# A two-layer graph network block: buffers for the P parts, order of the loads, place of the bias, masks and clearing

**Trace summary.** How to read it: one execution, slowest core, us unless ns; L and a number is a source line. 1 busy time by engine, 2 the same in 40 slices (tenths; PEclk the granted TensorE clock), 3 DMA queues, 4 the chain that set the end, 5 groups by cost and what they waited for, 6 DMA issues and landing times. The chain is left out here.

```text
span 4455.1 us, 95051 instructions
## 1 busy us (share of the span) xinstructions
PE 3263.5 (73%) x18290; PEld 2692.8 (60%) x18290; DVE 2678.9 (60%) x10867; ACT 1480.6 (33%) x4321; POOL 3238.9 (73%) x3426
## 2 busy tenths in 40 slices
PE   4788888888667777777767777777776777777766
PEld 3555566566446666666656666666665666666655
DVE  3677777877766666666654444444443555555555
ACT  3666666767432222222221211111111222222221
POOL 3777777777657777777767777777776777777775
PEclk8788877878778888788877777777776777777787
DMA  4333333333232222222222222222222222222222
GB/s 119 98 97 96 97 96 97 100 95 100 61 75 69 69 69 69 70 70 69 70 60 64 66 66 65 65 65 65 65 65 58 73 72 72 72 72 72 72 72 60
DMA packets 367560, 337.10 MB, mean 76 GB/s; under 512 B 165873, under 2 KB 299925, under 8 KB 367510
## 3 DMA queue, kind: packets, MB, share of 16 engines
q0 software_dynamic: 106496, 218.32, 19.1%
q1 hardware_dynamic: 257770, 115.05, 9.9%
q10 hardware_dynamic: 3244, 3.20, 0.3%
HBM read 303.71 MB, written 32.45 MB: 75 GB/s over the span
## 5 line engine op out<-in xcount | busy, mean ns | idle before, releaser
L740 POOL DMA_INDIRECT rows<-h_tab,idx_stage x2496 | 2367.6, 949 | 814.7 <-issue 688.9
L1228 PE MATMUL bank<-arena,rows 128*128 128x128 f32 x4992 | 1107.0, 336 | 867.5 <-DMA rows<-h_tab,idx_stage 808.7
L1228 PEld LDWEIGHTS bank<-arena,rows 128*128 128x128 f32 x4992 | 799.5, 218 | 1128.8 <-DMA rows<-h_tab,idx_stage 991.6
L1250 PE MATMUL bank<-arena,w_all 128*128 128x128 f32 x4992 | 1015.3, 389 | 2.5 <-ACT arena L1290 2.5
L740 POOL DMA_INDIRECT rows<-q_tab,idx_stage x832 | 799.7, 961 | 259.9 <-issue 230.8
L1250 PEld LDWEIGHTS bank<-arena,w_all 128*128 128x128 f32 x4992 | 972.9, 299 | 6.1 <-ACT arena L1290 3.1
L750 ACT CAST idx_stage<-src_c 128x4 int32 (+1 forms) x848 | 161.0, 191 | 2402.2 <-PE bank L1228 2305.0
L1396 DVE TENSOR_TENSOR acc<-acc,bank 128x16 f32 x2496 | 430.4, 172 | 655.5 <-PE bank L1250 380.4
L1377 DVE TENSOR_SCALAR arena<-iota_row,arena 128x128 f32<-128x128 f32 x1664 | 483.1, 370 | 15.2
L1290 ACT COPY arena<-bank 128x512 f32<-128x512 f32 x624 | 360.8, 578 | 0.0
L840 PE MATMUL bank<-ident,rows 128*128 128x128 f32 x832 | 208.0, 326 | 158.9 <-DMA rows<-q_tab,idx_stage 155.3
(11 more groups left out here) (200 smaller groups left out, 3948.1 us busy)
## 6 DMA issues: line engine op xcount, KB each, us to landing
rows<-h_tab,idx_stage POOLq DMA_INDIRECT x2496
arena<-reset_tab SPq DMA_DIRECT2D x104, 256.0 KB
arena<-h_tab SPq DMA_DIRECT2D x416, 64.0 KB
h_tab<-arena SPq DMA_DIRECT2D x209, 64.0 KB, 2.0
p_ring<-p_tab SPq DMA_DIRECT2D x832, 12.0 KB
rows<-q_tab,idx_stage POOLq DMA_INDIRECT x832
arena<-fac_tab SPq DMA_DIRECT2D x832, 0.8 KB
arena<-rel_tab SPq DMA_DIRECT2D x208, 48.0 KB
```

Of the source, the lines that this page charges most:

```text
L740: pool.indirect_dma_start(rows[:, t, :], None, table, bass.IndirectOffsetOnAxis(ap=idx_stage[:, t:t + 1], axis=0)).then_inc(row_landed[t], 16)
L1228: last = nc.tensor.matmul(banks[c][:, t * P:(t + 1) * P], rows[:, slot * GROUP + t, :], onehot[:, c, t, :], start=(t == 0), stop=True, ski ...
L1250: last = nc.tensor.matmul(banks[4 + q][:, 0:2 * GROUP * WINDOW].rearrange("p (t n) -> p t n", n=WINDOW), w_here[:, r * P:(r + 1) * P], z_s ...
```

**Timings so far.**

| measure | value |
|---|---|
| median of three runs | 4456.65 us (4452.01 to 4456.98) |
| profiled execution, its own time | 4456.81 us |
| its span in the trace | 4455.1 us |
| TensorE matmul busy | 3263.5 us, 73% |
| GpSimd busy | 3238.9 us, 73% |
| VectorE busy | 2678.9 us, 60% |
| ScalarE busy | 1480.6 us, 33% |
| mean granted TensorE clock | 0.777 of full speed |
| DMA | 337.10 MB, mean 76 GB/s |

**Reference program.**

```python
feat = concatenate([x[dst], x[src] - x[dst]], -1)
m = mish(feat @ W1 + b1) @ W2 + b2
agg = segment_max(m, dst, num_segments=N)
agg = where(isneginf(agg), 0.0, agg)                 # nodes without an edge
y = (agg - mean(agg, 0)) * rsqrt(var(agg, 0) + eps) * gamma + beta
x1 = layernorm(x + y)
h = x1
for W, root, b in layers:                            # three of them
    msg = (h @ W[edge_type])[src] / count(edge_type, dst)
    h = res + relu(segment_sum(msg, dst) + h @ root + b)      # res = x1 @ res_w + res_b
out = layernorm(x1 + h)
```

**Modification.** Setup: `p_parts` gets four buffers in place of two, and so does the remainder `left`; `q_rows` and the two further buffers of `left` move to `rows`. The source list is issued first from ScalarE's queue, the later pieces of `x` go on SyncE's queue behind the lists, the casts of two lists go from ScalarE to GpSimd, and the facts of the order are taken two chunks later. Sweeps: VectorE stages the first 16 index columns in one operation, and the last tiles gather only real edges (10 in tile 830, none in tile 831). Edge sweep: the merge adds b2, and the weights of the convolutions are loaded in its steps 4 to 6. Normalisation: GpSimd's mask goes, the mask and the product are one VectorE operation without b2; odd chunks of `y_t` are made by GpSimd; ScalarE clears `acc2`. Convolutions: layer 0 adds into `acc2`, and ScalarE clears the next layer's sums at the start of the first two sweeps, where VectorE cleared `acc` at the start of layer 1 and GpSimd both arrays before layer 0.

```diff
-        p_parts = scratch[:, 0:SPLIT * CHUNK].bitcast(BF16).rearrange("p (k t c d) -> p k t c d", k=2, t=GROUP, c=SPLIT)
+        p_parts = w_all[:, 0:2 * SPLIT * CHUNK].bitcast(BF16).rearrange("p (k t c d) -> p k t c d", k=4, t=GROUP, c=SPLIT)
+        q_rows = rows[:, 0:2 * GROUP, :].rearrange("p (k t) d -> p k t d", k=2)
+        left_more = rows[:, 2 * GROUP:4 * GROUP, :].rearrange("p (k t) d -> p k t d", k=2)
...
+                load_edges(sp, 0)
...
+                load_x(sp, 1)
+                load_edges(sp, 2)
...
+                    load_x(sp, 2)
+                    load_x(sp, 3)
...
+                pool.wait_ge(ints_landed[1], 48)
+                pool.tensor_copy(src_f, src_i).then_inc(cast_ready, 1)
+                pool.wait_ge(ints_landed[2], 48)
+                pool.tensor_copy(type_f, type_i).then_inc(cast_ready, 1)
...
-                for i, (a, b) in enumerate(PIECES):
-                    act.dma_start(x_all[:, a:b, :], x[a * P:b * P, :].rearrange("(t p) d -> p t d", p=P)
-                                  ).then_inc(x_landed[i], 16)
...
-                act.wait_ge(ints_landed[1], 48)
-                nc.scalar.copy(src_f, src_i).then_inc(cast_ready, 1)
-                act.wait_ge(ints_landed[2], 48)
-                nc.scalar.copy(type_f, type_i).then_inc(cast_ready, 1)
+                load_x(act, 0)
+                load_edges(act, 1)
+                nc.scalar.preload_act_table_set("natural_log_exp_and_others")
...
-                        if c >= 2:
-                            act.wait_ge(p_stored[k], 16 * (c // 2))
-                        nc.scalar.copy(p_parts[:, k, 0:n, 0, :], left[:, k, 0:n, :]).then_inc(p0_made, 1)
+                        if c >= 4:
+                            act.wait_ge(p_stored[c % 4], 16 * (c // 4))
+                        nc.scalar.copy(p_parts[:, c % 4, 0:n, 0, :], left_of(c)).then_inc(p0_made, 1)
...
+                        n = edges_of(i * SLOTS * GROUP + t) if isinstance(i, int) else P
+                        if n:
+                            pool.indirect_dma_start(rows[0:n, t, :], None, table,
...
+        def stage_first(dve):
+
+            nc.vector.tensor_copy(idx_stage[:, :], src_c[:, 0:SLOTS * GROUP]).then_inc(idx_ready, SLOTS)
...
+                        if isinstance(s, int) and SLOTS <= s < SLOTS + LAYERS:
+
+                            n = s - SLOTS
+                            sp.dma_start(w_all[:, n * R * P:(n + 1) * R * P].rearrange("p (r n) -> p r n", n=P),
+                                         conv_w[n].rearrange("r d n -> d r n")).then_inc(landed, 16)
...
-                                nc.vector.tensor_tensor(acc[:, bass.ds(w, WINDOW)], acc[:, bass.ds(w, WINDOW)],
-                                                        banks[6 + c][:, t * WINDOW:(t + 1) * WINDOW], ALU.max).then_inc(merged, 1)
+                                nc.vector.scalar_tensor_tensor(out=acc[:, bass.ds(w, WINDOW)], in0=banks[6 + c][:, t * WINDOW:(t + 1) * WINDOW],
+                                                               scalar=cols[:, 0:1], in1=acc[:, bass.ds(w, WINDOW)],
+                                                               op0=ALU.add, op1=ALU.max).then_inc(merged, 1)
...
-                    dve.wait_ge(stood, s + 1)
-                    link(nc.vector.scalar_tensor_tensor(out=here, in0=here, scalar=cols[:, 0:1], in1=nodes_ok[:, s % 3, :],
-                                                        op0=ALU.add, op1=ALU.mult))
+                    link(nc.vector.scalar_tensor_tensor(out=here, in0=here, scalar=-BIG / 2, in1=here,
+                                                        op0=ALU.is_gt, op1=ALU.mult))
...
+                nc.scalar.activation(acc2[:, :], ident[:, None, :].to_broadcast([P, NP // P, P]), ACT.Copy, scale=0.0)
...
+                for c in range(1, CHUNKS, 2):
...
+                    pool.tensor_scalar(y_t[:, c % 3, 0:width(c)], acc[:, c * CHUNK:c * CHUNK + width(c)], norm[:, 0:1],
+                                       norm[:, 1:2], ALU.mult, ALU.add).then_inc(y_ready[1], 1)
...
-                    for k in range(SLOTS):
-                        stage_indices(act, k, k)
+                    if not final:
+                        nc.scalar.activation(next_sums[:, :], ident[:, None, :].to_broadcast([P, NP // P, P]), ACT.Copy, scale=0.0)
...
-                    if layer == 1:
-                        nc.vector.memset(acc[:, :], 0.0)
+                    stage_first(dve)
```

More of the change, by code:

```diff
@@ L82, in build_gnn @@
     TILES = GROUPS * GROUP
+    FULL_TILES = -(-E // P)
     BLOCKS = -(-(TILES + GROUP * SLOTS) // P)
@@ L225, in build_gnn @@
         q_stored = [sem(f"q_stored{k}") for k in range(2)]
-        p_stored = [sem(f"p_stored{k}") for k in range(2)]
+        p_stored = [sem(f"p_stored{k}") for k in range(4)]
         w1_landed, b1_landed, lo_row_landed, pads_ready, consts_ready, tail_ready = (sem(n) for n in (
@@ L233, in build_gnn @@
         table_turned, table_copied, facts_turned = (sem(n) for n in ("table_turned", "table_copied", "facts_turned"))
+        y_ready = [sem(f"y_ready{k}") for k in range(2)]
         chunk_stored = [sem(f"chunk_stored{k}") for k in range(3)]
@@ L288, in build_gnn, with left_of, load_edges, load_x @@
         PIECES = [(0, GROUP), (GROUP, 4 * GROUP), (4 * GROUP, 8 * GROUP), (8 * GROUP, TILES_X)]
+        def left_of(c):
+            n = width(c) // P
+            return (left, left_more)[c // 2 % 2][:, c % 2, 0:n, :]
         def piece_of(c):
             return next(i for i, (a, b) in enumerate(PIECES) if c * GROUP < b) if c * GROUP < TILES_X else len(PIECES)
+        def load_edges(engine, i):
+            table, edges = ((dst_i, dst), (src_i, src), (type_i, edge_type))[i]
+            engine.dma_start(table[:, 0:WHOLE, :],
+                             edges[0:WHOLE * P * P].rearrange("(a q e) -> q a e", q=P, e=P)).then_inc(ints_landed[i], 16)
+            engine.wait_ge(pads_ready, 1)
+            engine.dma_start(table[0:FULL - WHOLE * P, WHOLE, :],
+                             edges[WHOLE * P * P:FULL * P].rearrange("(q e) -> q e", e=P)).then_inc(ints_landed[i], 16)
+            engine.dma_start(table[FULL - WHOLE * P:FULL - WHOLE * P + 1, WHOLE, 0:TAIL],
+                             edges[FULL * P:E].rearrange("(a e) -> a e", a=1)).then_inc(ints_landed[i], 16)
+        def load_x(engine, i):
+            a, b = PIECES[i]
+            engine.dma_start(x_all[:, a:b, :], x[a * P:b * P, :].rearrange("(t p) d -> p t d", p=P)).then_inc(x_landed[i], 16)
         with nc.Block() as block:
@@ new lines, in _ @@
+                sp.dma_start(w_pq[:, P:2 * P], w1[D:2 * D, :]).then_inc(w1_landed, 16)
+                sp.dma_start(w1a[:, :], w1[0:D, :]).then_inc(w1_landed, 16)
+                sp.dma_start(b1_rows[:, :], b1.rearrange("(a n) -> a n", a=1).to_broadcast([P, P])).then_inc(b1_landed, 16)
+                load_x(sp, 1)
+                load_edges(sp, 2)
+                sp.wait_ge(consts_ready, 1)
+                sp.dma_start(span_tab[COLS:COLS + 2 * GROUP].rearrange("(a n) -> a n", a=1), past_end[:, :]).then_inc(span_stored, 16)
@@ L310, in _ @@
+                sp.wait_ge(span_ready, 1)
                 with nc.allow_non_contiguous_dma("one value per tile, rows of 256 bytes"):
-                    sp.wait_ge(consts_ready, 1)
-                    sp.dma_start(span_tab[COLS:COLS + 2 * GROUP].rearrange("(a n) -> a n", a=1), past_end[:, :]).then_inc(span_stored, 16)
-                    sp.wait_ge(span_ready, 1)
                     sp.dma_start(span_tab[0:COLS].rearrange("(a q) -> q a", q=P), lo_c).then_inc(span_stored, 16)
+                    load_x(sp, 2)
+                    load_x(sp, 3)
+                    sp.wait_ge(tail_ready, 1)
+                    sp.dma_start(x_all[0:N - TILES_X * P, TILES_X, :], x[TILES_X * P:N, :]).then_inc(x_landed[len(PIECES)], 16)
@@ L340, in _ @@
                     sp.wait_ge(q_stored[k], 16 * ((CHUNKS + 1 - k) // 2))
-                    sp.wait_ge(p_stored[k], 16 * ((CHUNKS + 1 - k) // 2))
+                for k in range(4):
+                    sp.wait_ge(p_stored[k], 16 * ((CHUNKS + 3 - k) // 4))
             @block.gpsimd
@@ L369, in third_part @@
                 def third_part(c):
-                    k, n = c % 2, width(c) // P
+                    n = width(c) // P
                     pool.wait_ge(p1_made, c + 1)
-                    pool.tensor_tensor(p_parts[:, k, 0:n, 2, :], left[:, k, 0:n, :], p_parts[:, k, 0:n, 1, :],
+                    pool.tensor_tensor(p_parts[:, c % 4, 0:n, 2, :], left_of(c), p_parts[:, c % 4, 0:n, 1, :],
                                        ALU.subtract).then_inc(p2_made, 1)
@@ L376, in third_part @@
                     pool.memset(cnt[:, c * CHUNK:c * CHUNK + n * P], 0.0)
-                for c in range(2):
+                for c in range(5):
                     third_part(c)
@@ L393, in _ @@
                 pool.tensor_scalar(pair[:, 2:3], breach, 0.0, None, ALU.is_gt).then_inc(order_known, 1)
```

(96 more changed lines are left out.)

21 lines of the change are left out of this document (6 added, 15 removed).

**Predicted.** The prediction placed the gain mostly at stage edges left exposed by barriers, with the sweeps' repeating steps nearly unchanged. Setup 20, normalisation 10, sweeps 6 and clearing 2, less 2 for the merge, gave 36 us: 4420 us, between 4400 and 4441.

**Outcome.** Change in run time: -0.84%.

| | before | after |
|---|---|---|
| median | 4454.80 us (4 runs, 4452.01 to 4456.98) | 4417.06 us (4 runs, 4413.52 to 4422.16) |
| ratio, 95% interval | 1 | 0.9916 (0.9899 to 0.9934) |
| span of the profiled execution | 4455.1 us | 4411.9 us |
| VectorE busy | 2678.9 us | 2693.7 us |
| GpSimd busy | 3238.9 us | 3213.3 us |

What follows compares the result with a forecast made beforehand.

Steps and rivals of the forecast that it cites:

- Setup, 20 us forecast: Before the edge sweep: ending the wait for stores of P and starting earlier together save 20 us.
- ScalarE's wait for the store of P: Setup: four buffers end this 24.6 us wait; half, 12 us, counted because chunks still need 2.6 us of matmuls.
- the earlier start: Setup: starting without ScalarE's casts saves 8 us, since the load order gives part back to later pieces of x.
- Normalisation, 10 us forecast: Normalisation block: cheaper masked parts, no wait for the first mask and shared y_t save about 10 us, all on the path.
- four products at 1 us less: Normalisation: four masked parts on VectorE, 2.49 us beside GpSimd and 1.50 us alone, each take 1 us less.
- 3.9 us for the first mask: Normalisation: VectorE no longer waits for GpSimd's first mask, saving 3.9 us (19.28/5).
- something for y_t: Normalisation: sharing y_t between two engines saves an unsized part of the about 10 us.
- Sweeps, 6 us forecast: Four sweeps: one gather fewer, one short and earlier indices save about 1.5 us in each, 6 us.
- 2 us for layer 1's clearing: Start of layer 1: losing VectorE's clearing saves an estimated 2 us.
- Merge, a few ns more: Edge sweep: three-operand merge, 832 times, costs a few ns more, mostly hidden; 2 us allowed with the weights' loads.
- the way to the other side: Edge sweep: merge costs 60 ns more and VectorE's order sets pace, adding 50 us, about 4470 us; slower given 0.06.

**Why the prediction held, point by point.**

**The main cause.** The change gained 37.7 us (4454.8 to 4417.1 us), almost all of it where barriers expose a stage: the setup ends 20 to 22 us earlier (first gather of the edge sweep at 90.8 us, or 91.8 and 93.3 in two runs with the same setup, against 113.0), and the normalisation block is 9 to 10 us shorter (62.6 to 64.0 us, against 72.8). One gather fewer in each of four sweeps, at 1.25 us each, gives most of the rest. The forecast was 36 us, so 4420 us.

**Setup, 20 us forecast.** The setup writes two tables, P and Q, in 13 chunks. The step was that ScalarE's wait for the store of P, 24.6 us in all, would end with four buffers and be worth half, 12 us, and the earlier start 8 us. With two buffers put back alone, the wait returned (27.5 us), most chunks took 5.1 us again and the first gather came at 106.0 us: 13 to 15 us. With the old order of loads and ScalarE's casts put back alone, it came at 97.4 us: 4 to 7 us. The sum was right; of its parts the first was a little too small and the second a little too large, and about 1.3 us of the stage came from indices staged earlier at the start of the edge sweep, which had been counted elsewhere. The wait was halved for the 2.6 us of P and Q matmuls that a chunk still needs. That was not the limit met: from the fifth chunk on a step fell from 5.18 to 3.92 us, and ScalarE now waits 18.3 us for the stores of Q, which kept two buffers. So half came out near the truth for another reason than the one given. That part of the early start goes back to the later pieces of `x`, as the forecast said, fits the trace: they hold SyncE's queue until 26.73 us, and the first store of Q, ready at 16.8 us, is issued behind them at 31.79 us. With the loads put back it was issued at 29.52 us, and the waits for stores of Q fell to 10.9 us.

**Normalisation, 10 us forecast.** The terms were four products at 1 us less, 3.9 us for the first mask and something for y_t. Measured 10.05 us. Of these, 7.05 us came before the first y_t: the wait for the first mask (3.4 us) went, the five products fell from 13.3 to 7.2 us, and 2.6 us came in for the reciprocal of the counts, which the forecast had not placed. The products gave 6.1 us and not 4, since the first had taken 4.33 us. Another 1.5 us lie between the first y_t and the end of the last rows, and 1.5 us between these and the first gather of layer 0, for a reason that is not shown. The mechanism held; that the sum came out at 10 is in part luck, as the 2.1 us more of the products and the 2.6 us of the reciprocal were both left out and nearly cancel. Putting GpSimd's mask back, together with the reciprocal's old place behind the statistics, cost 12 us in the block (one run). The mechanism in the kernel before is seen in its products, 2.49 us beside GpSimd's masks and 1.50 us once the masks were made (GpSimd then cleared a sum by a memset). The Trainium skill, SBUF — State Buffer, section "SBUF: two separate sides", says that a VectorE operation with two inputs in SBUF and a GpSimd operation that reads SBUF take a shared pair of ports as a lock, so that one blocks. The traces agree that they hinder each other, but which of the two is held differs: in the kernel before, the first product beside a mask took 4.33 us and that mask 3.36 us, hardly less than one alone (3.41 us); with the mask put back, the products stayed at 1.46 us, the masks beside them took 4.64 us, and VectorE waited 1.5 us for each.

The sharing of y_t between ScalarE and GpSimd, for which the forecast allowed "something", shows in the spacing of ScalarE's chunks, about 1.8 us in place of 2.2, so that y_t took 2.8 us less from its first chunk to its last. Only 1.5 us of this reached the end of the block's last rows of `h`, which stand 8.04 us (before: 6.82 us) for a store issued behind that of the factor table. That this store is the cause is read from the order of the queue and was not tried by itself, and neither was the move of the weights' loads out of this block.

**Sweeps, 6 us forecast, and 2 us for layer 1's clearing.** The forecast's reasons were one gather fewer, a short last gather and earlier indices, 1.5 us a sweep. Measured from first to last gather, the four sweeps lost 3.3, 2.0, 1.1 and 1.0 us, 7.4 together. The reason is the pace: every gather but the first of a sweep starts 0.3 us after the one before it has ended, so a gather left out is 1.25 us off. The means over all five kernels with 831 gathers a sweep bear this out in the three convolution sweeps, 1.5, 1.3 and 1.2 us below the kernel before. In the edge sweep these five lie between 1045.2 and 1051.0 us, against 1052.1, so no more than the one gather can be put down to the change there. Earlier indices did not shorten the stretch between two convolution sweeps (18.86 to 19.03 us, 19.49 to 18.69 us). They helped where the edge sweep starts, by 1.3 us, which stand above with the setup. The short last gather took 0.88 us in place of 0.94, and no stretch shows it. VectorE's clearing in layer 1 took 5.29 us but ran beside the first gathers, so taking it away gave nothing: layer 1's gathers became 1.10 us shorter, no more than the one left out.

**Merge, a few ns more, and the way to the other side.** The forecast allowed 2 us against the change; for the way to the other side, 4470 us, it asked that the merge cost 60 ns more and that VectorE's order set the edge sweep's pace. The few ns were mis-sized: adding the bias made the merge's operation 63 ns longer (167 to 230 ns), 52 us over 832 of them. The second condition did not hold: with the two-operand merge put back and the bias left out, VectorE's merges took 52.1 us less, and the kernel took 4418.0 us, no less than the changed kernel's 4417.1. So the allowance of 2 us was not needed. The gathers on GpSimd pace the edge sweep, and VectorE had room. This could have been read before the change: in the waits of the kernel before, all gathers but the first of each sweep waited 0.3 us, and the 831 steps at 1.25 us are 1039 us of the 1052 us that the edge sweep's gathers took.

**What to carry to other kernels.**

An engine whose busy share is 73% can be the one that sets the pace, if each of its waits is the same short gap: multiply start-to-start spacing by count and compare it with the stage, and work taken from or put on another engine there costs nothing as long as that engine keeps up, as VectorE did here with 52 us more. What is left to gain lies in that engine's own count of instructions, and where barriers expose single engines, at the first and last work of a stage. When a wait for a buffer is taken away, look for the buffer that will be waited for next, and count only the part between the two. When loads are moved to another queue, look at what stands behind them there.

**What was not expected of the hardware.**

- A 128x16 merge with one operand in PSUM took 167 to 168 ns as a two-operand maximum and 230 ns as an add of a per-partition scalar and a maximum. On 128x1250 in SBUF, the mask and product in one operation took 1.44 us, the product with a separate mask 1.46 us.
- The gathers' spacing had a median of 1.25 us in every sweep of every kernel run here, with 52 us more or less of VectorE's work beside them; in the edge sweep 30 to 47 of some 830 steps took 1.4 to 1.66 us. The profile shows 0.94 us of a usual step as busy. The Trainium skill, Perfetto Trace Analysis, section "GPSIMD Engine Instruction", advises to time GpSimd by the spacing of starts rather than by the reported duration; these traces agree.
- ScalarE clears 128x6272 by a scaled copy in 5.42 us, as VectorE does by a memset in 5.29 us.
